# A single-head attention phase written out, with three buffers per load, more batches in work, and penalties on VectorE

**Trace summary.** The page is one execution under the profiler, slowest core; times in us unless marked ns, Lnnn a source line. Parts: engine busy times, 40 slices in busy tenths (PEclk is TensorE's granted clock), DMA queues, the critical chain, the costliest instruction groups (busy, mean ns, idle before and its releaser), DMA issues. The chain is left out here.

```text
span 6165.9 us, 116141 instructions
## 1 busy us (share of the span) xinstructions
PE 5536.9 (90%) x40832; PEld 3652.8 (59%) x40832; DVE 4356.2 (71%) x12007; ACT 3243.2 (53%) x4795; POOL 1787.1 (29%) x1263
## 2 busy tenths in 40 slices
PE   6999999997679999999999797774996999999996
PEld 3666666666545555555555486553894666666653
DVE  6877887777666666666666686445776787787775
ACT  3666666665434444444444464332553666666664
POOL 2222222214222222222222154442662222222220
PEclk9999999998879999999999898886997999999998
DMA  3332333312233333333332252663332233232330
GB/s 77 78 73 68 78 73 78 72 42 75 75 97 82 74 75 75 82 77 82 75 75 71 61 106 56 186 187 93 120 97 70 64 73 75 67 73 69 70 72 13
DMA packets 214590, 494.12 MB, mean 80 GB/s; under 512 B 35212, under 2 KB 147523, under 8 KB 213854
## 3 DMA queue, kind: packets, MB, share of 16 engines
q1 hardware_dynamic: 208422, 482.96, 32.2%
q0 software_dynamic: 5632, 4.23, 0.3%
HBM read 262.38 MB, written 12.97 MB: 45 GB/s over the span
## 5 line engine op out<-in xcount | busy, mean ns | idle before, releaser
L850 PE MATMUL a_max<-a_stack,a_qblk 96*100 96x482 f32 (+1 forms) x4608 | 2003.0, 455 | 113.0 <-DVE a_mx L671 35.1
L550 ACT ACTIVATE a_probs<-a_scores 128x800 f32<-128x800 f32 (+1 forms) x1536 | 1281.3, 838 | 1015.4 <-PE a_scores L867 652.3
L863 PE MATMUL a_scores<-a_qblk,a_stack 128*128 128x400 f32 (+1 forms) x4608 | 1378.4, 372 | 5.8 <-POOL a_qblk L455 2.9
L665 DVE CUSTOM_DVE_ANT_0 a_dump<-a_max,a_mqf 100x482 f32<-100x482 f32 (+1 forms) x1536 | 978.4, 657 | 426.1 <-PE a_max L850 395.3
L850 PEld LDWEIGHTS a_max<-a_stack,a_qblk 96*100 96x100 f32 x4608 | 767.2, 167 | 743.6 <-issue 206.3
L671 DVE CUSTOM_DVE_ANT_0 a_dump<-a_max,a_penq 100x482 f32<-100x482 f32 (+1 forms) x1536 | 955.6, 657 | 274.8 <-PE a_max L850 253.9
L657 DVE TENSOR_REDUCE a_mx<-a_max 100x1 f32<-100x482 f32 (+1 forms) x1536 | 941.8, 655 | 258.9 <-PE a_max L850 241.2
L879 PE MATMUL a_pv<-a_probs,a_v_aug 128*32 128x200 f32 x18432 | 1052.5, 340 | 3.6 <-ACT a_probs L548 2.0
L863 PEld LDWEIGHTS a_scores<-a_qblk,a_stack 128*128 128x128 f32 (+1 forms) x4608 | 840.1, 186 | 181.4 <-issue 52.6
L548 ACT ACTIVATE a_probs<-a_scores,a_kbias 128x800 f32<-128x800 f32 (+1 forms) x768 | 699.2, 926 | 404.1 <-PE a_scores L863 401.5
L431 POOL TENSOR_TENSOR a_klo<-a_kf,a_khi 128x1444 fp32r<-128x1444 f32 x96 | 316.1, 3293 | 1504.3 <-ACT a_khi L511 1061.6
(11 more groups left out here) (437 smaller groups left out, 7328.0 us busy)
## 6 DMA issues: line engine op xcount, KB each, us to landing
a_stack<-a_khi SPq DMA_DIRECT2D x768, 180.5 KB, 3.4
a_ctxT<-in_ctxT_dram SPq DMA_DIRECT2D x128, 722.0 KB, 8.1
a_stack<-a_klo SPq DMA_DIRECT2D x384, 180.5 KB, 3.5
f_wb<-weights_by_token SPq DMA_DIRECT2D x16, 1600.0 KB
f_wb<-weights_by_token SPq DMA_DIRECT2D x64, 400.0 KB, 6.3
a_ctxn<-in_ctxn_dram SPq DMA_DIRECT2D x32, 704.0 KB
a_mt_i<-in_mask1T_dram SPq DMA_DIRECT2D x32, 600.0 KB
a_mq_i<-in_mask_dram SPq DMA_DIRECT2D x32, 564.1 KB
```

What stands on the lines that cost most here:

```text
L550: act.activation(out_, in_, ACT.Exp, scale=scale).then_inc(sc_free, 1)
L665: nc.vector.tensor_tensor_reduce(dump[:, k % 2, 0:n], src, mqf[:, b % 2, o:o + n], 1.0, -3.0e38, ALU.mult, ALU.max, out_).then_inc(mx_free, 1)
L850: pe.matmul(to[0:S, 0:n], qblk[0:96, b % 2, HALF * h + head, :], stack[0:96, b % 2, g, o:o + n], start=True, stop=True).then_inc(mx_full, 1)
L863: ins = pe.matmul(out_, stack[:, b % 2, 2 * h + g, kt * D:kt * D + r], qblk[:, b % 2, HALF * h + 4 * g:HALF * h + 4 * g + 4, :].rearrange( ...
```

**Timings so far.**

| | before |
|---|---|
| median of 3 runs | 6189.42 us (6177.2 to 6207.19) |
| the profiled execution | 6167.71 us, its span 6165.9 us |
| this phase, from its first mask load to the end of its last write to `x` | 3844.4 to 4244.6 us of the span |
| last weighting of probabilities ends | 4212.2 us |
| TensorE, idle ahead of the score matmuls (L2901), in 3930 to 4250 us | 52.4 us, of it 32.5 us until the copy of `qbk` (L2745) and 16.5 us until a `ctxT` load |
| VectorE, the operation of L2811 on 100x1 elements, in the same stretch | 24.4 us for 26, mean 939 ns; the like operation of L2812 451 ns |
| VectorE, one penalty-add over 100x482 (L2802) | 658 ns |
| TensorE in the timeline of 4196 to 4262 us: 8 turned tiles, 16 weighting matmuls | 0.85 us, 2.12 us |

**Computes.**

```python
Q = queries @ Wq + bq
K = keys @ Wk + bk
V = values @ Wv + bv
scores = jnp.einsum('bik,bjk->bij', Q, K) / SCALE
scores = jnp.where(mask == 0, -jnp.inf, scores)
probs = jax.nn.softmax(scores, axis=-1)
context = jnp.einsum('bij,bjk->bik', probs, V)
mu = jnp.mean(context, axis=-1, keepdims=True)
var = jnp.var(context, axis=-1, keepdims=True)
normed = (context - mu) * jax.lax.rsqrt(var + EPS)
return normed * ln_gamma + ln_beta
```

**Change tried.** The two-batch loop becomes 34 written-out iterations. Loads get three buffers and an order of their own; the four constants that only the late steps need are loaded later; each mask load is split into 96 and 4 rows. The natural-order context is loaded with 11 consecutive rows per partition, and the turned tiles take every eleventh key to match. TensorE runs weighting one batch behind turning, and projects queries three batches ahead. VectorE makes the penalties. The layer norm is done in three parts (batches 0 to 15, 16 to 27, 28 to 31), the first two inside the iterations; GpSimd applies gamma and beta to all of it. The diff, cut:

```diff
+    RUN = KT - 1
+    RINGS = 3
+    WIDE = 96
+    PARTS = ((0, 16), (16, 28), (28, B))
...
-        loads = [(wq[:, :], w["wq"]), (wkT[:, :], w["wkT"]), (wv[:, :], w["wv"]), (bq[:, :], w["bq"]), (bk[:, :], w["bk"]),
-                 (bv[:, :], w["bv"].partition_broadcast(S)), (gamma[:, :], w["gamma"].partition_broadcast(S)),
-                 (beta[:, :], w["beta"].partition_broadcast(S))]
-        LOADED = 16 * len(loads)
-        ctxT = sb("ctxT", [D, 2, KEYS])
-        ctxn = sb("ctxn", [D, 2, KT, D])
-        mask_i = sb("mask_i", [S, 2, KEYS], I32)
+        loads = [(wq[:, :], w["wq"]), (wkT[:, :], w["wkT"]), (bq[:, :], w["bq"]), (bk[:, :], w["bk"])]
+        later = [(wv[:, :], w["wv"]), (bv[:, :], w["bv"].partition_broadcast(S)),
+                 (gamma[:, :], w["gamma"].partition_broadcast(S)), (beta[:, :], w["beta"].partition_broadcast(S))]
+        ctxT = sb("ctxT", [D, RINGS, KEYS])
+        ctxn = sb("ctxn", [D, RINGS, KT, D])
+        mask_i = sb("mask_i", [S, RINGS, KEYS], I32)
...
+        qk = sb("qk", [D, 3, S])
+        qbk = sb("qbk", [S, 4])
...
+        rs = sb("rs", [S, 4])
...
+        norm_at, update_at, stats_at = {}, {}, {}
+        for i, (lo, hi) in enumerate(PARTS[:-1]):
+            stats_at[hi + 2] = i
+            for b in range(lo, hi):
+                norm_at.setdefault(hi + 3 + (b - lo) * (PARTS[i + 1][1] - hi - 2) // (hi - lo), []).append(b)
+        for i, bs in norm_at.items():
+            for b in bs:
+                if b % BLK == BLK - 1:
+                    update_at.setdefault(i + 1, []).append(b // BLK)
...
+            def mask_load(b):
+                if b >= RINGS:
+                    sp.wait_ge(pen_ready, b - RINGS + 1)
+                sp.dma_start(mask_i[0:WIDE, b % RINGS, :], dram["mask2"][b][0:WIDE, :]).then_inc(mask_in[b % RINGS], 16)
+                sp.dma_start(mask_i[WIDE:S, b % RINGS, :], dram["mask2"][b][WIDE:S, :]).then_inc(mask_in[b % RINGS], 16)
+
+            def ctxT_load(b):
+                if b >= RINGS:
+                    sp.wait_ge(scores_done, NCH * (b - RINGS + 1))
+                sp.dma_start(ctxT[:, b % RINGS, :], dram["ctxT"][b]).then_inc(ctxT_in[b % RINGS], 16)
+
+            def ctxn_load(b):
+                if b >= RINGS:
+                    sp.wait_ge(pv_done, 3 * (b - RINGS + 1))
+                sp.dma_start(ctxn[:, b % RINGS, 0:RUN, :], dram["ctxn"][b][0:RUN * D, :].rearrange("(p t) d -> p t d", t=RUN)
+                             ).then_inc(ctxn_in[b % RINGS], 16)
+                sp.dma_start(ctxn[0:LAST, b % RINGS, RUN, :], dram["ctxn"][b][RUN * D:KEYS, :]).then_inc(ctxn_in[b % RINGS], 16)
+
+            ctxT_load(0)
+            mask_load(0)
+            mask_load(1)
+            for dst, src in later:
+                sp.dma_start(dst, src).then_inc(later_in, 16)
+            for b in range(B):
+                if b + 2 < B:
+                    mask_load(b + 2)
+                if b + 1 < B:
+                    ctxT_load(b + 1)
+                ctxn_load(b)
...
-            def penalty(b):
-
-                pool.wait_ge(mask_in[par(b)], 16 * (nth(b) + 1))
-                if needed(NCH * (num(b) - 1)):
-                    pool.wait_ge(masked, NCH * (num(b) - 1))
-                apart(pool, passed["pool"])
-                pool.tensor_scalar(pen[:, par(b), :], mask_i[:, par(b), :], 0, FAR, ALU.is_equal, ALU.mult).then_inc(pen_ready, 1)
...
+            pool.wait_ge(later_in, 64)
+            for j in range(B // BLK):
+                v = con[:, BLK * j:BLK * (j + 1), :]
+                pool.wait_ge(normed, BLK * (j + 1))
...
+            for b in range(3):
+                q_out(b)
+                qk_out(b)
+            for i in range(B):
+                exponential(i)
+                if i + 3 < B:
+                    q_out(i + 3)
+                turned_copy(i, 0)
+                if i + 3 < B:
+                    qk_out(i + 3)
+                turned_copy(i, 1)
+                turned_copy(i, 2)
+                if i in stats_at:
+                    root(stats_at[i])
+            root(len(PARTS) - 1)
...
+            def penalty(b):
+                dve.wait_ge(mask_in[b % RINGS], 32 * uses(b))
+                if b >= 2:
+                    dve.wait_ge(masked, NCH * (b - 1))
+                nc.vector.tensor_scalar(pen[:, b % 2, :], mask_i[:, b % RINGS, :], 0, FAR, ALU.is_equal, ALU.mult).then_inc(pen_ready, 1)
...
+            def normalise(b):
+                nc.vector.tensor_scalar(con[:, b, :], con[:, b, :], mean[:, b:b + 1], rstd[:, b:b + 1],
+                                        ALU.subtract, ALU.mult).then_inc(normed, 1)
+
+            def update_x(j):
+                v, r = con[:, BLK * j:BLK * (j + 1), :], x[:, BLK * j:BLK * (j + 1), :]
+                dve.wait_ge(shifted, j + 1)
+                nc.vector.scalar_tensor_tensor(r, v, gate, r, ALU.mult, ALU.add)
+
+            penalty(0)
+            penalty(1)
...
+            for i in range(B + 2):
                 for k in range(NCH):
...
+                    if i + 1 < B:
+                        mask_scores(i + 1, k)
+                    if k == 1 and i >= 2:
+                        context_out(i - 2)
+                if i + 1 < B:
+                    maximum(i + 1)
+                if i - 1 in stats_at:
+                    scales(stats_at[i - 1])
+                for b in norm_at.get(i, ()):
+                    normalise(b)
+                for j in update_at.get(i, ()):
+                    update_x(j)
+                if i + 2 < B:
+                    penalty(i + 2)
+                if 1 <= i <= B:
+                    weighted_copy(i - 1)
+                if i in stats_at:
+                    deviations(stats_at[i])
+            last = len(PARTS) - 1
+            deviations(last)
+            scales(last)
+            for b in range(*PARTS[last]):
+                normalise(b)
+            done = sorted(j for js in update_at.values() for j in js)
             for j in range(B // BLK):
...
+                if j not in done:
+                    update_x(j)
...
             def turn(b, g):
-                pe.wait_ge(exp_done, num(b) + 1)
-                if needed(3 * num(b) + g - 1):
-                    pe.wait_ge(turned_out, 3 * num(b) + g - 1)
-                for t in range(GT[g]):
-                    o = (4 * g + t) * D
-                    r = min(D, KEYS - o)
-                    ins = pe.transpose(p_t[(par(b) + g) % 2][0:r, t * S:(t + 1) * S], probs[:, par(b), o:o + r], ident[0:S, 0:S])
...
+                    return
+                pe.wait_ge(exp_done, b + 1)
+                if 3 * b + g >= 2:
+                    pe.wait_ge(turned_out, 3 * b + g - 1)
+                whole = probs[:, b % 2, 0:RUN * D].rearrange("p (k t) -> p t k", t=RUN)
                 for t in range(GT[g]):
                     tile = 4 * g + t
-                    r = D if tile < KT - 1 else LAST
-                    ins = pe.matmul(p_o[:, 0:S], ctxn[0:r, par(b), tile, :], probsT[0:r, g, t * S:(t + 1) * S],
+                    src = whole[:, tile, :] if tile < RUN else probs[:, b % 2, RUN * D:KEYS]
+                    r = D if tile < RUN else LAST
+                    ins = pe.transpose(p_t[(3 * b + g) % 2][0:r, t * S:(t + 1) * S], src, ident[0:S, 0:S])
+                ins.then_inc(turned, 1)
...
+            for b in range(3):
+                q_proj(b)
+                qk_proj(b)
+                if b == 0:
+                    for k in range(NCH):
+                        scores(0, k)
+            for i in range(B + 2):
+                scores(i + 1, 0)
+                pv(i - 1, 0)
+                if i >= 2:
+                    values(i - 2)
+                scores(i + 1, 1)
+                pv(i - 1, 1)
+                if i + 3 < B:
+                    q_proj(i + 3)
+                scores(i + 1, 2)
+                turn(i, 0)
+                if i + 3 < B:
+                    qk_proj(i + 3)
+                turn(i, 1)
+                pv(i - 1, 2)
+                turn(i, 2)
```

More of the change, by code:

```diff
@@ L2646, in wide_attention_phase @@
         p_c = ps("context", [S, 512])
[L2648 to L2652, removed]
+        weights_in, later_in = sem("weights_in"), sem("later_in")
+        ctxT_in = [sem(f"ctxT_in{i}") for i in range(RINGS)]
+        ctxn_in = [sem(f"ctxn_in{i}") for i in range(RINGS)]
+        mask_in = [sem(f"mask_in{i}") for i in range(RINGS)]
         pen_ready = sem("pen_ready")
@@ L2661, in wide_attention_phase, with uses @@
         GT = [min(4, KT - 4 * g) for g in range(3)]
[L2663 to L2672, removed]
+        def uses(b):
+            return b // RINGS + 1
+        norm_at, update_at, stats_at = {}, {}, {}
[7 more added lines that the diff above has]
+                    update_at.setdefault(i + 1, []).append(b // BLK)
         @block.sync
@@ L2747, in exponential @@
-            def exponential(b):
[L2748 to L2754, removed]
+                act.wait_ge(qk_done, b + 1)
@@ new lines, in qk_out @@
```

(144 more changed lines are left out.)

115 lines of the change are left out of this document (46 added, 69 removed).

**Outcome.** Faster: a run takes 1.7% less time than it did.

The changed kernel takes 6089.32 us (median of 4 runs, 6081.95 to 6093.18) beside 6195.77 us before (4 runs); the ratio is 0.9833, 95% interval 0.9819 to 0.9847. The profiled execution has a span of 6091.3 us at a granted clock of 0.953 (0.947 before). In the kernel with the old order of loads, further down, one of four executions took 7567.71 us at a granted clock of 0.645; it is left out there.

A forecast was written before the change was run, and what follows sets the result against it. A cycle through several engines, none full, bounded the phase, with TensorE the bound afterwards. Savings of 68 us over batches, 22 us tail and 3 us start, less 6 us for a stage, made 87 us: 6189 to 6104 us, range 6070 to 6145.

The forecast's parts named there:

- TensorE bounds the phase afterwards: Attention phase after the change: TensorE sets the time at 8.8 us per batch, 7.7 us at full clock plus clock and strided-read allowances.
- A cycle through the engines bounded the kernel, and the new order cuts it: Phase before: no engine full, a cycle through several engines makes a batch 11.0 us; earlier queries and later weighting shorten it.
- GpSimd's 5.07 us and VectorE's 939 ns operation: Within each 11.0 us batch: GpSimd's penalty takes 5.07 us, and one late 100x1 VectorE operation averages 939 ns.
- A third buffer lets loads run ahead: Loads of the phase: a third buffer lets them run ahead, as part of cutting the cycle; no size of its own.
- 31 batches times 2.2 us, 68 us: Steady part of the phase: each of 31 batches falls from 11.0 to 8.8 us, saving 68 us.
- VectorE at 7.5 us per batch: VectorE after the change: 4.7 us plus under 2.0 us penalties and about 0.8 us layer norm, below TensorE.
- Loads at a share of 0.81, less with longer runs: DMA engines in the phase: share rises from 0.65 at 11.0 us to 0.81 at 8.8 us, less with longer runs.
- Tail: After the last batch: 30.8 us falls to about 9 us with four batches left to normalise, saving 22 us.
- The extra pipeline stage: One more pipeline stage in the phase costs about 6 us.
- Start: Start of the phase: saves about 3 us, the penalty taking 2 us against 5.07 us.
- The strongest way to the other side: TensorE's 12 strided weight loads per batch: at 0.5 us more each, about 14 us per batch, program about 6255 us; slower 0.02.

**Why the prediction was right, and where it was not.**

The prediction gave 6104 us (6070 to 6145) and "faster", and 6089.32 us was measured. The program gained 106 us where 87 us were forecast. The time is right; of the mechanism, one part is right (TensorE bounds the phase afterwards), and the part on what had held it back is not.

The main cause of the outcome is that a batch of the phase fell from 11.03 to 8.14 us, 89.7 of the phase's 111.0 us, and two parts of the change did that. One is that the penalties left GpSimd: put back there alone, a batch took 10.11 us and the phase 63.9 us more. In that kernel their lateness was not the point (VectorE waited for a penalty once), but that VectorE's small add behind each maximum stood still beside them, 3.93 us for 0.16 us; a GpSimd instruction of the same kind whose result nobody reads took the whole gain back (6200.50 us). The other is the order in which the loads are issued. With the loads of mask, transposed and natural context of a batch behind one another again, in a two-buffer kernel with the engines' order of before, a batch took 9.17 in place of 7.73 us and the phase 50.4 us more. Together with long rows these two parts brought the old kernel, still a two-batch loop with its two buffers and its order on the engines, to 7.85 us per batch and 0.9843 of its time. The long rows were not tried alone there; in the written-out kernel with two buffers they were no help (7.31 us per batch with short rows, 7.61 us with long ones).

**A cycle through the engines bounded the kernel, and the new order cuts it: wrong in the place of the cut.** There was such a cycle, but with the engines' order of before put back in the changed kernel a batch took 8.26 us and the program 6083.30 us, no slower than the change. The cycle was slow because VectorE was held and loads were late, not because of its order.

**GpSimd's 5.07 us and VectorE's 939 ns operation: rightly named, not priced.** I counted the waits for penalties and gave the stretched operation no term of its own. Moving the penalties gained 30.3 us of the phase when nothing else was changed, and 63.9 us once the loads were in time.

**The order of the loads: not in the prediction at all.** It put the lateness of loads down to too few buffers and gave their order no term, though in the trace of before GpSimd waited 133.4 us for masks to land between 3930 and 4190 us. The old order of loads cost 50.4 us of the phase, nearly as much as the penalties.

**A third buffer lets loads run ahead: wrong.** With the same order on the engines the phase took 295.7 us with three buffers and 279.2 us with two; the timed ratios, 0.9819 and 0.9799, are within each other's noise, so what is shown is that it did not help. Loads did run ahead, but each took longer to land, 12.3 against 6.0 us. The first ten batches took 94.0 against 78.6 us, and later ones 7.61 us either way.

**TensorE bounds the phase afterwards: right, its term mis-sized.** From 4000 to 4070 us TensorE was busy 69.36 of 70 us. I took 9.2 us at clock 0.84 as 7.7 us at the full clock and then added 1.1 us, for a clock that would not rise wholly and for strided reads. The clock was 1.00 once TensorE had no gaps, and the strided reads cost 0.3 us, so that a batch with TensorE full took 7.61 us. The term "31 batches times 2.2 us, 68 us" measured 89.7 us, which is 21.7 of the 24.0 us by which the phase gained more than forecast. With two buffers and the engines' order of before it measured 102.5 us. So two misses, a period taken too long and a third buffer counted as a help, partly cancel, and that the sum came out within 15 us of the measured time is in part luck.

**VectorE at 7.5 us per batch: too high.** It was busy 42.94 of 70 us, 4.7 us in a batch of 7.6 us. The penalty took 0.91 us where I had set 2.0 us from three chunk additions, and the stretched operation, which was in my 4.7 us of before, was gone.

**Loads at a share of 0.81, less with longer runs: too low.** It was 0.94, at 259 GB/s. My scaling (0.65 at 11.0 us) gives 0.94 at 7.6 us, so the miss is mostly that of the period. Longer runs do take less: with two buffers and 7.6 us per batch the share was 0.81. The third buffer took that back (0.93 to 0.94).

**The ends: the tail right, the start half of what it was.** Tail: 22 us forecast, 21.7 us measured. The extra pipeline stage: 6 forecast as cost, 6.8 measured. Start: 3 forecast, 6.4 measured. The penalty was 4.2 us shorter there, and the first mask was there 9.5 us into the phase in place of 13.9 us, for which I had no term; making two penalties before the first maximum took part of it back.

**The strongest way to the other side**, 0.5 us more for each strided weight load, did not come: their median was 215 ns, against 140 ns from consecutive keys. (From its 14 us per batch the prediction's own sum gives about 6263 us, not 6255.) The Trainium skill, "SBUF — State Buffer", section "Door 1: The DMA port swizzle", states that an access in a new 16-byte line pays a penalty, so that four-byte numbers more than four apart are read more slowly; the trace agrees, by those 75 ns per load.

**What to carry to other kernels.**

When a small VectorE instruction shows a mean far above that of its twin on the next line, look what GpSimd runs at that moment: moving that work can be worth far more than its own length, and letting it run unread costs as much. When transfers queue on one issuing engine, order them by when they are needed and put last the one whose buffer is freed last; check this before adding buffers, as a buffer more may only lengthen the queue. Undo the parts of a large change one by one: here two of them, the third buffer and the new order on the engines, were together worth less than nothing (0.9833 against 0.9799), and the old loop with three edits had nearly all of the steady gain. Whether the new order would gain anything with two buffers was not run, but with the old one TensorE was busy 168.65 of 170 us already.

**What the runs showed of the hardware.**

- More transfers in flight did not move more bytes. With three buffers in place of two, in the same order on the engines, the DMA engines were occupied 92.6% in place of 81.2% between 3940 and 4110 us for about as many bytes (43.94 and 44.86 MB), and the transposed context took 12.3 in place of 6.0 us to land. In the first third of the phase fewer bytes moved: 234 GB/s with the engines fully occupied (1.03 in the profile), against 270 GB/s at 0.79 (3920 to 3940 us). The cause was not isolated; that more requests wait on one another is a guess.
- Long rows moved about 10% more bytes for the time that the DMA engines were occupied. With two buffers and otherwise the same kernel: 264 GB/s at 81.2% with rows of 5632 bytes, 278 GB/s at 94.2% with 512-byte rows, which is 325 and 295 GB/s for a full share. With three buffers: 265 GB/s at 94.2% and 241 GB/s at 94.5%, or 281 and 255. With two buffers this did not decide the time: TensorE did.
- Turning the probabilities from every eleventh key cost TensorE 0.3 us per batch (7.61 against 7.31 us with TensorE full).
- The compare and multiply over 100x1444 took GpSimd 5.07 us and VectorE 0.91 us, 0.63 ns per element, while VectorE's addition of penalties took 658 ns for 482, 1.37 ns per element.
- TensorE's granted clock was 0.84 in the steady stretch of before (4000 to 4070 us), with gaps of 1.8 to 3.5 us in most batches, and 1.00 after, without them. With the unread GpSimd instruction it was 0.74 to 0.77 in the steady stretches.
